# Gathering the layer 0 expert outputs through eight tiles of buffers in place of two

## What was changed

`G0` moves from the first four tiles of `ON` to the space of four of the eight head pairs of `Q` (free until layer 1's projection writes it), and has eight tiles of buffers. Each tile has a semaphore of its own, and GpSimd waits for VectorE's use of a tile eight back. The intermediate `GT` keeps its two tiles, and ScalarE's and VectorE's other waits stay.

```diff
+GDEEP = 8
...
-        G0 = ON[:, 0:4, :].rearrange("p (a c) d -> p a c d", a=2)
+        G0 = Q[:, 2:6, :].bitcast(F32).rearrange("p h (a c d) -> p (h a) c d", a=2, c=2)
         GT = ON[:, 4:6, :]
...
-        gathered = [sem(f"gathered{n}") for n in range(2)]
+        gathered = [sem(f"gathered{n}") for n in range(GDEEP)]
...
             for t in range(T):
-                if t >= 2:
-                    pool.wait_ge(g_used, t - 1)
+                if t >= GDEEP:
+                    pool.wait_ge(g_used, t - GDEEP + 1)
                 for c in range(2):
-                    pool.indirect_dma_start(G0[:, t % 2, c, :], None, slot_out[:, :],
+                    pool.indirect_dma_start(G0[:, t % GDEEP, c, :], None, slot_out[:, :],
                                             bass.IndirectOffsetOnAxis(ap=IX[:, c, t:t + 1], axis=0)
-                                            ).then_inc(gathered[t % 2], 16)
+                                            ).then_inc(gathered[t % GDEEP], 16)
...
-                act.wait_ge(gathered[t % 2], 32 * (t // 2 + 1))
+                act.wait_ge(gathered[t % GDEEP], 32 * (t // GDEEP + 1))
                 if t >= 2:
 
                     act.wait_ge(g_used, t - 1)
-                act.activation(GT[:, t % 2, :], G0[:, t % 2, 0, :], ACT.Copy, scale=W01[:, 0, t:t + 1]).then_inc(g_first, 1)
+                act.activation(GT[:, t % 2, :], G0[:, t % GDEEP, 0, :], ACT.Copy, scale=W01[:, 0, t:t + 1]).then_inc(g_first, 1)
...
-                dve.wait_ge(gathered[t % 2], 32 * (t // 2 + 1))
+                dve.wait_ge(gathered[t % GDEEP], 32 * (t // GDEEP + 1))
                 dve.wait_ge(g_first, t + 1)
                 if t >= 2:
                     x_new.wait(dve, ("F", 0, t - 2))
-                dve.scalar_tensor_tensor(out=GT2[:, 1, :], in0=G0[:, t % 2, 1, :], scalar=W01[:, 1, t:t + 1], in1=GT[:, t % 2, :],
+                dve.scalar_tensor_tensor(out=GT2[:, 1, :], in0=G0[:, t % GDEEP, 1, :], scalar=W01[:, 1, t:t + 1], in1=GT[:, t % 2, :],
                                          op0=ALU.mult, op1=ALU.add).then_inc(g_used, 1)
```

## What the kernel has to compute

```python
scores = xf @ Wg
ew, ei = jax.lax.top_k(scores, TOP_K)
ew = jax.nn.softmax(ew, axis=-1)
cw = jnp.zeros((T, E), dtype=x.dtype).at[jnp.arange(T)[:, None], ei].set(ew)
y = jnp.zeros_like(xf)
for e in range(E):
    h = jax.nn.silu(xf @ w1[e]) * (xf @ w3[e])
    y = y + cw[:, e:e + 1] * (h @ w2[e])
...
x = x + gb * _L0_ffn_ref(h, L0_ffn_Wg, L0_ffn_w1, L0_ffn_w3, L0_ffn_w2)
mod = (_silu(L1_c) @ L1_wmod).reshape(L1_c.shape[0], 6, 1, -1)
...
h = _layernorm(x, axis=-1) * (1 + ca) + sa
x = x + ga * _L1_attn_ref(h, L1_attn_Wq, L1_attn_Wk, L1_attn_Wv, L1_attn_Wo, L1_attn_gamma, L1_attn_beta)
```

## The kernel as it stood

| what | before |
|---|---|
| time, median of 3 runs | 2229.58 us (2228.79 to 2229.98) |
| the profiled execution | 2228.1 us, span 2226.7 us |
| busy: PE, DVE, ACT, POOL | 1880.4, 1326.3, 671.4, 616.9 us |
| stretch 977 to 1042 us: PE, DVE, ACT, POOL busy | 8.2, 45.5, 28.1, 35.1 us |
| the 32 gathers | issued 977.4 to 1032.0 us |

### Profiler output for the unedited kernel

The page is one execution under the profiler, slowest core; times in us unless marked ns, Lnnn a source line. Parts: engine busy times, 40 slices in busy tenths (PEclk is TensorE's granted clock), DMA queues, the critical chain, the costliest instruction groups (busy, mean ns, idle before and its releaser), DMA issues.

```text
span 2226.7 us, 30621 instructions
## 1 busy us (share of the span) xinstructions
PE 1880.4 (84%) x9990; PEld 1396.1 (63%) x9990; DVE 1326.3 (60%) x3168; ACT 671.4 (30%) x1215; POOL 616.9 (28%) x928
## 2 busy tenths in 40 slices
PE   4799878997169999961788788699999999999998
PEld 3554465445158899951534544478878877887886
DVE  7776267645523333346655645676676666667667
ACT  2445543564222222224654555310010011001000
POOL 5212351224645545025333433311101001010100
PEclk8889997997579999985899989799999999999999
DMA  4000000001233322121000000100000000000001
GB/s 172 1 3 2 2 1 2 3 3 64 97 98 94 115 82 81 32 81 43 1 1 1 1 1 1 53 20 28 19 20 29 19 19 20 29 19 20 29 9 38
DMA packets 49526, 75.19 MB, mean 34 GB/s; under 512 B 5780, under 2 KB 39318, under 8 KB 49400
## 3 DMA queue, kind: packets, MB, share of 16 engines
q1 hardware_dynamic: 42632, 45.88, 6.4%
q0 software_dynamic: 6768, 27.66, 3.9%
HBM read 56.74 MB, written 16.78 MB: 33 GB/s over the span
## 4 chain that ended last, share of the span: by engine, by line
PE 70%; DVE 15%; ACT 6%; issue 4%; POOL 3%; DMA 1%; DVEq 0%; SPq 0%; POOLq 0%; ACTq 0%
PE PS L1613 46%; PE PS L1743 6%; PE PS L1730 6%; PE PS L1650 4%; DVE MP L1244 3%; ACT PR L969 2%; PE PS L1701 2%; POOL slot_in L810 1%; PE PS L1837 1%; DVE AC L1546 1%; ACT KA L941 1%; PE PS L1624 1%; DMA ON<-slot_out,IX 1%; PE PS L1634 1%; PE PS L1654 1%
## 5 line engine op out<-in xcount | busy, mean ns | idle before, releaser
L1546 DVE SCALAR_TENSOR_TENSOR AC<-PS,WP,AC 128x256 f32<-128x256 f32 x896 | 392.7, 479 | 204.4 <-PE PS L1613 199.2
L1613 PE MATMUL PS<-EH,XH 128*128 128x512 f32 x1024 | 410.3, 401 | 0.3
L1613 PE MATMUL PS<-EH,XL 128*128 128x512 f32 x1024 | 404.8, 395 | 0.0
L1613 PE MATMUL PS<-EL,XH 128*128 128x512 f32 x1024 | 404.6, 395 | 0.0
L969 ACT ACTIVATE PR<-PS 128x1024 f32<-128x1024 f32 (+4 forms) x448 | 269.4, 655 | 233.6 <-PE PS L1730 231.5
L769 POOL TENSOR_SCALAR_AFFINE_SELECT PR<-PR 128x128 f32<-128x128 f32 x512 | 147.2, 292 | 393.4 <-ACT PR L969 321.1
L857 POOL TENSOR_TENSOR EL<-ER,EH 128x1024 fp32r<-128x1024 f32 x32 | 77.3, 2416 | 638.6 <-ACT EH L1066 638.6
L1244 DVE TENSOR_REDUCE MP<-PS 128x1 f32<-128x512 f32 (+3 forms) x384 | 198.1, 552 | 75.1 <-PE PS L1654 50.1
L1613 PEld LDWEIGHTS PS<-EH,XH 128*128 128x128 f32 x1024 | 193.3, 189 | 45.2 <-DVE AC L1546 2.1
L1613 PEld LDWEIGHTS PS<-EH,XL 128*128 128x128 f32 x1024 | 193.2, 189 | 45.0
L1613 PEld LDWEIGHTS PS<-EL,XH 128*128 128x128 f32 x1024 | 193.5, 189 | 41.8
(11 more groups left out here) (281 smaller groups left out, 3028.7 us busy)
## 6 DMA issues: line engine op xcount, KB each, us to landing
ER<-in_ew SPq DMA_DIRECT2D x64, 256.0 KB, 2.8
R<-in_w POOLq DMA_DIRECT2D x14, 896.0 KB, 5.1
RW<-in_w POOLq DMA_DIRECT2D x7, 896.0 KB, 5.7
XT<-slot_in SPq DMA_DIRECT2D x39, 128.0 KB, 2.2
slot_out<-YO SPq DMA_DIRECT2D x39, 128.0 KB, 1.7
slot_in<-OT SPq DMA_DIRECT2D x19, 256.0 KB, 7.3
X<-in_x SPq DMA_DIRECT2D x1, 2048.0 KB, 11.5
out_x<-OUT_T SPq DMA_DIRECT2D x16, 128.0 KB, 1.7
```

What stands on the lines that cost most here:

```text
L1546: dve.scalar_tensor_tensor(out=acc, in0=PS[:, 2 + t % 4, e * D:(e + 1) * D], scalar=weights[:, t, e:e + 1], in1=acc, op0=ALU.mult, op1=ALU ...
L1613: ins = pe.matmul(out_, a, w, start=first and n == 0, stop=last and n == len(pairs) - 1, skip_group_check=True)
```

## Measured

New time over old: 0.9964, so close to no change.

| what | before | after |
|---|---|---|
| time, median of 6 runs | 2229.16 us (2227.19 to 2229.98) | 2220.78 us (2217.62 to 2222.45) |
| the profiled execution | 2228.1 us, span 2226.7 us | 2218.66 us, span 2217.2 us |

The ratio is 0.9964, with a 95% interval of 0.9954 to 0.9974: 8.0 us less (5.8 to 10.3). The gain is small, 0.4% of the kernel, and clear of the scatter.

What follows compares the result with a forecast made beforehand. The prediction took VectorE to bound the stretch: 7.9 us of its waiting goes, less about half a microsecond for the third tile, so 2229.6 - 7.4 = 2222.2 us. Range 2219.5 to 2225.0 us, chance of faster 0.87.

Steps and rivals of the forecast that it cites:

- VectorE sets the end of the stretch: Between the last expert output and layer 2's attention, TensorE restarts only behind VectorE's gate, at 1044.43; only VectorE's idle time counts.
- 7.9 us of VectorE's 15.7 us of waiting can go: In the gather loop, 7.9 us of VectorE's waiting for ScalarE stems from the round trip: free, issue twice, land, scale.
- the first tile's 7.8 us stay: Of VectorE's 15.7 us waiting for ScalarE, 7.8 us is the first tile, which the change leaves alone.
- VectorE's own work in the loop is 44.2 us: VectorE's loop time without the avoidable waits: 52.1 less 7.9 us, 2.76 us a tile.
- GpSimd stays ahead: With eight tiles GpSimd issues gathers without a pause, 2.56 us a tile against VectorE's 2.76, so VectorE stays behind.
- VectorE ends the loop near 1029.9: VectorE should reach the end of the gather loop near 1029.9 in place of 1037.6.
- the forecast's 1021: Time by which the last of 32 gathers was to land, their issue ending about 1018.3.
- ScalarE's two scaled tiles are enough: The scaled tile keeps two buffers; ScalarE running two tiles ahead of VectorE was to hide it.
- Half a microsecond is lost on the third tile: Third tile's gathers, issued during layer 1's weight loads, may land in 6.4 us, not 2.8; costs about half a microsecond.
- The strongest way to a slower kernel: Gathers delay layer 1's weight loads; VectorE's fold begins at 1009.6, not 997.6, giving 2234 us; chance of slower 0.02.
- What follows only moves up: Everything after the gather loop was to start earlier by the gain, its length unchanged: 2229.6 - 7.4 = 2222.2 us.

## Review

### Why the prediction was right, and where a term was off

The main cause: the kernel took 8.0 us less because VectorE, which sets the end of this stretch, no longer waits for tiles that GpSimd was kept from fetching. Before the change GpSimd could issue the gathers of a tile only when VectorE had used the tile two back, and the trip from there until VectorE can use the next tile in that buffer is 5.0 to 5.1 us, longer than the 3.76 us of work that VectorE had meanwhile wherever it had only tiles to do. It was shown by putting that one wait back into the changed kernel, with eight tiles of buffers, their new place and their eight semaphores left as they are: the kernel took 2227.74 us against 2227.85 us for the kernel before, and the loop from the first gather to the statistics of all tiles 60.27 us, as in the kernel before (60.26 us). With the change the loop takes 52.35 us.

- *VectorE sets the end of the stretch, so only its idle time can be won.* Right. With the change VectorE waits only for the first tile, and with 7.4 us of work added to VectorE the loop from that tile on grew by 7.3 us and the kernel was back at the time of before (ratio 1.0006).
- *7.9 us of VectorE's 15.7 us of waiting can go; the first tile's 7.8 us stay.* The mechanism is right, the size a little too large. The 7 later waits vanished and one of 7.5 us stayed; the loop is 7.91 us shorter. That this equals the 7.9 us is luck: 0.35 us of it is the first tile coming earlier after the first gather (7.83 against 8.18 us), which scattered by 0.5 us over the traces. VectorE's part is 7.56 us (52.08 to 44.52). Each of the idle times includes the 0.04 us that VectorE also leaves between two instructions when it waits for nothing, 0.3 us in the seven, so only about 7.6 us could be won.
- *VectorE's own work in the loop is 44.2 us, GpSimd stays ahead, and VectorE ends the loop near 1029.9.* Right but for the sums. VectorE took 44.52 us. The last gather was issued at 1017.07 and, by the usual 2.8 us counted from the issue, landed near 1020 (the forecast's 1021 counted them from the end of the row), while VectorE came to that tile at 1026.04:

```profile
1026.04 0.48 DVE L1487 SCALAR_TENSOR_TENSOR GT<-Q,W,ON 128x256 f32<-128x256 f32 x1
```

  The 1029.9 follows from neither of the forecast's gains, as 1037.63 less 7.9 is 1029.7 and less 7.4 is 1030.2. The loop ended at 1028.16, from a first gather 1.56 us earlier. The statement that VectorE is slower per tile held only on average, 2.8 against 2.6 us: between its other work it is faster, 2.12 us. With three tiles of buffers in use that, and two long gather rows, left two waits of 0.5 us at the end of the loop. With four there were none.
- *ScalarE's two scaled tiles are enough.* Right: ScalarE now waits for VectorE (11.0 us) and never the other way after the first tile.
- *Half a microsecond is lost on the third tile, which is now issued while layer 1's weights still load.* This term was mis-sized: it cost nothing. The slow landings did reach further, up to 6.1 us among the gathers of the first three tiles against 2.8 us later. But ScalarE had scaled the third tile at 986.72, ahead of VectorE's turn at 987.88, which came 2.12 us after the one before, the pace without a wait:

```profile
986.23 0.49 ACT L1051 ACTIVATE ON<-Q,W 128x256 f32<-128x256 f32 x1
...
987.88 0.48 DVE L1487 SCALAR_TENSOR_TENSOR GT<-Q,W,ON 128x256 f32<-128x256 f32 x1
```

- *The strongest way to a slower kernel, gathers that hold back layer 1's weight loads.* It did not happen: VectorE's fold of the weights began at 995.79 without a wait, 20.0 us after the first gather. The forecast had it 20.2 us after it if nothing held it back, and 12 us later if the loads did.

```profile
995.79 0.69 DVE L1154 TENSOR_TENSOR PR<-PR,GB 128x512 f32<-128x512 f32 x1
```

- *What follows only moves up.* Right: from TensorE's return to the end it took 1182.27 us before and 1182.24 us after, in a part that scattered by 1.3 us over six traces.

The predicted 2222.2 us was the old median less 7.4 us, 7.9 less 0.5 for the third tile; the measured ratio stands for 8.0 us. The term that was mis-sized is the one on the third tile, which measured nothing. Against it stand the 0.3 us of ordinary gaps that were counted as idle time, so that the forecast 7.4 us lies close to VectorE's 7.56 us by two errors that nearly cancel. The rest of the way to the 2220.78 us is 0.4 us by which the kernel before, over six runs, was faster than its first median (2229.16 against 2229.58 us), and what is left is less than the 3 us by which the part ahead of the change scatters.

The Trainium skill, Perfetto Trace Analysis, "Optimization Strategy", says that a gap that repeats on the engine that should be saturated can mean too few buffers for the next tile. The traces agree: VectorE's seven later waits, 0.5 to 1.9 us each, went away with more tiles in use, and all seven came back when GpSimd was again held to two of the eight tiles.

### What to carry to other kernels

To size a ring of buffers, take from a trace the time from the freeing of a buffer to the moment at which the consumer can use what was next loaded into it (here 5.0 us). Compare it with the consumer's own work on the tiles in between: with two buffers 2 x 2.12 - 0.48 = 3.76 us, with three 3 x 2.12 - 0.48 = 5.88 us. The first number of buffers whose work is longer than the trip ends the waits that the trip causes. One more is needed where the producer, in a stretch, is slower than the consumer and has to live on its lead. Here two left 7 waits, three left two of 0.5 us in the stretch where GpSimd was slower, four left none, and eight added nothing.

The gain to expect is the consumer's idle time at that wait, without the first tile and without the ordinary gap in each (here 7.6 us), and not the larger idle times of the engines upstream. GpSimd's 16.5 us fell to 0.3 us, and ScalarE, which had idled 38.0 us for gathers, still idled 27.2 us with the change (16.2 for gathers, 11.0 for VectorE); the kernel gained 8.0 us.

### What the runs showed of the hardware

Some gather rows on GpSimd are longer than the usual 0.95 us while VectorE makes the low parts of the weights. In the kernel after the ones at 1013.48 and 1015.15 us took 1.37 and 1.62 us; in the kernel before one took 2.17 us there. It does not hold for each: the row at 1012.22 lies within VectorE's 1.76 us operation, but for its first 0.05 us, and took 0.95 us.

```profile
1012.22 0.95 POOL L842 DMA_INDIRECT Q<-slot_out,IX  x1 [0.30 <-issue]
1012.27 1.76 DVE L1168 TENSOR_TENSOR WL<-PR,WH 128x1536 fp32r<-128x1536 f32 x1
1013.48 1.37 POOL L842 DMA_INDIRECT Q<-slot_out,IX  x1 [0.30 <-issue]
...
1014.54 1.00 DVE L1172 SCALAR_TENSOR_TENSOR BZ<-BZ,CST,PR 2x768 fp32r<-2x768 f32 x1
1015.15 1.62 POOL L842 DMA_INDIRECT Q<-slot_out,IX  x1 [0.30 <-issue]
```

With eight tiles of buffers the long rows cost nothing, as GpSimd was ahead by then. With three tiles rows of 2.16 and 1.62 us fell just before the two waits that stayed. What links the long rows to VectorE's work was not tested.
